# A conditioned transformer block on one core: four of six modulation sections become jobs of the first batch's units

## The chip, the cores and the metric

The kernel runs on one core of a Trainium2 chip. The metric is the device time of one execution in microseconds (us). A measurement is the median of several runs, and each kernel has one profiled execution besides, on which all rows below rest.

## What is computed

The reference, cut to what matters. There are 8 sequences (batches) of 512 rows with 576 features, 16 heads of 36, and one condition vector for each batch:

```python
mods = (silu(c) @ ada_w + ada_b)[:, None, :]        # 8 x 6*576
m0, m1, m2, m3, m4, m5 = split(mods, 6)
y = layer_norm(x) * (1 + m1) + m0
x = x + m2 * (attention(y, qkv_w, qkv_b) @ out_w + out_b)
y = layer_norm(x) * (1 + m4) + m3
x = x + m5 * (gelu(y @ w1 + b1) @ w2 + b2)
```

Sections 0 and 1 of `mods` (shift and scale) are wanted for the first q, k and v; section 2 for the first attention output, sections 3 to 5 only for the second half of the program. The bias of v passes through attention unchanged, so the kernel folds it into the output bias: `bias_o = bv @ wo + bo`.

## The kernel before

All five engines run programs written out by hand, which meet at semaphores. To keep float32 precision each operand is split in a high and a low part (`_hi`, `_lo`); a product is three matmuls for each piece of 128 features. The splitting is a copy on ACT and a subtraction on DVE or POOL.

The program has three parts. In the **prologue** the sections of `mods` are computed (`section`, L1513: for each half of 288 columns 5 matmuls, 10 passes on PE, from a piece of `ada_w` in `raw`), x of batch 0 is normalised (L1078) and turned (`transpose_y`, L452 to L454), modulated to y (`modulate`, L870 and L873, and `y_low`, L1083), and most of batch 0's q and k (chunks "P", `project`, L1421) and v ("V", `project_v`, L1450) are made. A chunk goes from SBUF to the DRAM tensor `qk_scr` and comes back as stacks `qs`, `ks`; with the first stack the row maxima of the first four heads are found (`scores` on PE, L1492; `max_of` on DVE, L1105), with three scores after each V. The negated maxima are turned on PE (L1501, "M"), copied by ACT and loaded as two more rows into `qs` (`load_neg`, L499).

In the **attention part** each batch has 32 units. A unit computes scores of half a head into `sct` on PE, the exponential on ACT (L979), their split on ACT, DVE and, for every second unit, half on POOL (`e_lo`, L782), the product with v on PE, and two scores for later maxima. A table (`unit_jobs`) gives each unit further jobs, which PE does inside it: "T" turns x of the next batch, "P" and "V" make its q, k and v, "X", "XT" and "Y" turn and project the attention output of the batch before, "M" turns maxima. Jobs use two PSUM banks (`mm`) in turn, in the order of the table, so a job waits until the job two before it has been read. The first batch has a table of its own ("first"). The **last part** is the second half of the block.

The order around the change, in the prologue:

- SP issues all loads on one queue: the condition, section 0, the bias of all sections, section 1, x, the q,k weights in two halves of 576 columns, small vectors. Then it stores each section of `mods` to DRAM as it is made and loads the next; after sections 0 and 1 it waits for both stores and gathers shift and scale of batch 0 back, one feature to a partition (`gather_mod`, into `modt`). It does so for every batch.
- PE: sections 0 and 1; five turns of x; section 2; chunks 0 to 2; section 3; the bias product (L1537); sections 4 and 5; chunks 3 to 6; six V products (`V_FIRST`) with the scores; M; chunk 7.
- ACT splits both halves of the q,k weights (`weights_high`, L900) before it modulates, those of v and wo after chunk 2; DVE subtracts (`weights_low`, L1164 and L1167). The tail of 64 features is stored twice, in the lower and upper partitions.
- POOL sets the ones rows of `ks` (L733) and the ones of `v_sb` after all sections are done, and makes `rstd` (`inverse_deviation`, L714 and L716).

Batch 1's x is loaded, its moments taken and normalised in units 2 to 7 of the first batch.

Of the kernel before, what the change touches and what calls it, by code (L numbers as in the profile page):

```python
# [25 lines left out]
H, HD = 16, 36  # L26
# [52 lines left out]

def unit_jobs(kind):  # L80
# [7 lines left out]
    put(0, "P", 0, NC - 1)  # L88
    if kind == "first":
        put(1, "V", 0, 1, 2)  # L90
        put(3, "V", 0, 1, 3)
        turns, chunks, values = (8, 9, 10, 11, 12), (14, 16, 18, 20, 23, 25, 27, 29), (19, 22, 24, 28)
    else:
        turns, chunks, values = (4, 5, 7, 8, 9), (11, 13, 16, 19, 23, 25, 27, 29), (17, 21, 24, 28)
        for t in range(NT):
            put(1 + t, "V", 0, 1, t)
# [24 lines left out]
def in_order(jobs):  # L121
# [50 lines left out]
SCORES_WITH_V = 3  # L172
# [4 lines left out]
LN_FIRST = {2: (0,), 3: (1,), 4: (2,), 5: (3,)}, {6: (0, 1), 7: (2, 3)}  # L177
# [34 lines left out]
def conditioned_block(nc, x, cond_t, wqk, bqk, wv, bv, wo, bo, w1, b1, w2, b2, ada_w, ada_b, out):  # L212
# [16 lines left out]
    modt = lay.tile("modt", [P, 2, NK])  # L229
# [37 lines left out]
    xt = lay.tile("xt", [P, NT, D])  # L267
    resid_tmp = lay.tile("resid_tmp", [P, D])
# [13 lines left out]
    lay.at = e_at  # L282
# [7 lines left out]
    cond_e = lay.tile("cond_e", [P, NK, B])  # L290
    cond_s = lay.tile("cond_s", [P, NK, B])
    bv_sb = lay.tile("bv_sb", [P, NK])
    bo_row = lay.tile("bo_row", [1, D])
    assert lay.at <= a_end <= nc.sbuf_usable_end, (lay.at, a_end)
    lay.at = v_at
    mod_row = lay.tile("mod_row", [B, 2, D])
    adab_sb = lay.tile("adab_sb", [B, 6, D])
    assert lay.at <= v_end
# [30 lines left out]
    assert lay.at <= e_at  # L329
# [46 lines left out]
    s_bo_full = sem("s_bo_full")  # L376
    s_bo_done = sem("s_bo_done")
    s_bo_out = sem("s_bo_out")
# [61 lines left out]
    def gather_mod(eng, section, b, done):  # L440

        src = mods[section:section + 2, b, :]
        for n in range(2):
            eng.dma_start(modt[:, n, 0:4], src[n, 0:4 * P].rearrange("(k p) -> p k", p=P)).then_inc(done, 16)
        tail = src[:, 4 * P:D].rearrange("s (p o) -> p s o", o=1)
        eng.dma_start(modt[0:TAIL, :, 4:5], tail).then_inc(done, 16)
        eng.dma_start(modt[TAIL:P, :, 4:5], tail).then_inc(done, 16)
# [22 lines left out]
    def _(sp):  # L470
# [68 lines left out]
        load_rows(sp, cond_sb, cond_t, s_cond_in)  # L539
        load_rows(sp, raw[0], ada_w[:, 0:D], s_ada[0])  # L540
        sp.dma_start(adab_sb[:, :, :].rearrange("p s d -> p (s d)"), ada_b.partition_broadcast(B)).then_inc(s_adab, 16)
        load_rows(sp, raw[1], ada_w[:, D:2 * D], s_ada[1])
        load_x(0, xn_in)
        for i in range(2):
            load_rows(sp, raw[2 + i], wqk[:, i * D:(i + 1) * D], s_rawk[i])
# [4 lines left out]
        sp.dma_start(bo_row[:, :], bo.rearrange("(o n) -> o n", o=1)).then_inc(s_small, 16)  # L550

        def next_section(s):

            sp.wait_ge(s_mod_row, 2 * s + 2)
            sp.dma_start(mods[s], mod_row[:, s % 2, :]).then_inc(s_mod_out[s % 2], 16)
            if s == 1:
                for i in range(2):
                    sp.wait_ge(s_mod_out[i], 16)
                gather_mod(sp, 0, 0, modt_in)
            if s + 2 < 6:  # L560
                load_rows(sp, raw[s % 2], ada_w[:, (s + 2) * D:(s + 3) * D], s_ada[s % 2])
# [19 lines left out]
        for c in range(3, 5):
            write_chunk(0, c)
        sp.wait_ge(s_const, 6)
        load_stack(0, 1, 0)
        load_stack(0, 1, 1)
        for c in range(5, NC - 2):
            write_chunk(0, c)
        load_neg(1, 0)
        write_chunk(0, NC - 2)

        def load_next(b):
# [3 lines left out]
            gather_mod(sp, 0, b, modt_in)  # L595
# [5 lines left out]
        def body(b, kind, ln=True):  # L601
            uses = body_uses(b, kind)
            if kind == "first":
                load_next(1)
# [1188 lines left out]
```

## Time and profile before

| | us |
|---|---|
| median of 3 runs (all: 2202.72, 2199.99, 2202.51) | 2202.51 |
| the profiled execution, its own time | 2200.64 |
| its span in the profile | 2198.8 |
| PE busy, share of the span | 2077.9, 95% |
| DVE, ACT, POOL busy | 1124.2, 1030.9, 434.6 |
| first exponential of batch 0 (end of the prologue) | 130.63 |
| first exponential of batch 1 | 265.36 |

The span runs from the first to the last instruction of the profile. Busy shares are means over stages with different limits; what a stage is limited by is read from a window of it and from the idle times that stand in brackets behind an instruction, with what ended them. A matmul in float32 counts as two records, so a group of 20 is 10 matmuls.

### The profile page before, as it was taken

The numbers are of one execution on the slowest core, as the hardware profiler recorded it, in microseconds if no ns is written. First come the engines' busy times: TensorE is split into PE (matmuls) and PEld (weight loads), VectorE is DVE, ScalarE is ACT, GpSimd is POOL, SyncE is SP. The second block draws the span as 40 slices with busy tenths as digits, with TensorE's granted clock in tenths as the row PEclk, the third lists the DMA queues.
The fourth block names the chain that finished last, engine by engine and source line by source line (L and its number), as shares of the span: only waits on it lengthen the run. The fifth ranks groups of instructions, "written<-read, shape, count | busy, mean of one in ns | idle before, by whom it ended". The sixth has DMA issues, their size and how long they took to land.

```text
span 2198.8 us, 29587 instructions
## 1 busy us (share of the span) xinstructions
PE 2077.9 (95%) x11676; PEld 1722.5 (78%) x11676; DVE 1124.2 (51%) x1955; ACT 1030.9 (47%) x1329; POOL 434.6 (20%) x411
## 2 busy tenths in 40 slices
PE   5888999999999999999986899999999999999998
PEld 2556778787787877878763898889889888988897
DVE  3377777778778777787787232221131212222212
ACT  2147576766767667676676223132222323232311
POOL 0012233333333332323235110101001010101010
PEclk8999999999999999999998899999999999999999
DMA  8523333343333443334461501002020202020100
GB/s 245 171 84 110 120 105 116 111 130 125 116 120 96 133 139 112 108 101 123 135 192 38 173 1 48 29 17 60 1 76 1 76 1 76 1 76 1 42 13 22
DMA packets 118127, 189.20 MB, mean 86 GB/s; under 512 B 33450, under 2 KB 33450, under 8 KB 117468
## 3 DMA queue, kind: packets, MB, share of 16 engines
q1 hardware_dynamic: 117092, 181.40, 26.4%
q10 hardware_dynamic: 896, 5.90, 0.8%
q8 instruction: 93, 1.52, 0.3%
q14 instruction: 46, 0.38, 0.1%
HBM read 129.99 MB, written 56.74 MB: 85 GB/s over the span
## 4 chain that ended last, share of the span: by engine, by line
PE 77%; DVE 7%; ACT 3%; issue 3%; POOL 1%; DMA 1%; SPq 0%; ACTq 0%; POOLq 0%
PE mm L1421 29%; PE pv L1729 9%; PE pv L1579 7%; PE sct L1732 6%; PE scs L1732 6%; PE mm L1450 4%; PE mm L1482 4%; PE scs L1492 4%; PE sct L1629 4%; DVE rowneg L1105 2%; DVE e_lo L1262 1%; PE mm L452 1%; PE pv L1589 1%; ACT e_hi L987 1%; DMA ks<-qk_scr 1%
## 5 line engine op out<-in xcount | busy, mean ns | idle before, releaser
L1347 DVE TENSOR_TENSOR h_lo<-g_f,h_hi 128x512 fp32r<-128x512 f32 x144 | 105.1, 730 | 690.0 <-ACT h_hi L1046 690.0
L1105 DVE TENSOR_REDUCE rowneg<-scs 128x1 f32<-128x512 f32 x512 | 345.9, 682 | 200.0 <-PE scs L1492 199.8
L1043 ACT ACTIVATE g_f<-mm,b_sb 128x512 f32<-128x512 f32 x144 | 99.1, 688 | 671.4 <-PE mm L1421 671.4
L979 ACT ACTIVATE e_f<-sct 128x1024 f32<-128x1024 f32 x256 | 260.4, 1017 | 122.9 <-PE sct L1629 119.9
L782 POOL TENSOR_TENSOR e_lo<-e_f,e_hi 128x512 fp32r<-128x512 f32 x128 | 169.4, 1323 | 693.3 <-ACT e_hi L987 693.2
L1421 PE MATMUL mm<-z_hi,w_hi 128*128 128x512 f32 x720 | 285.2, 396 | 2.5 <-DVE z_lo L1255 2.0
L1421 PE MATMUL mm<-z_lo,w_hi 128*128 128x512 f32 x720 | 284.3, 395 | 0.0
L1729 PE MATMUL pv<-w_piece,h_hi 128*128 128x256 f32 x1024 | 279.0, 281 | 0.5 <-DVE h_lo L1347 0.5
L987 ACT ACTIVATE e_hi<-e_f 128x1024 fp32r<-128x1024 f32 x256 | 270.9, 1058 | 7.2
L1262 DVE TENSOR_TENSOR e_lo<-e_f,e_hi 128x1024 fp32r<-128x1024 f32 (+1 forms) x256 | 259.4, 1013 | 8.0 <-ACT e_hi L987 7.7
L1492 PE MATMUL scs<-ks,qs 108*128 108x512 f32 x512 | 222.2, 438 | 22.9 <-DVE rowneg L1105 16.5
L1421 PE MATMUL mm<-z_hi,w_lo 128*128 128x512 f32 x576 | 227.7, 395 | 0.0
L1729 PEld LDWEIGHTS pv<-w_piece,h_hi 128*128 128x128 f32 x1024 | 192.3, 188 | 7.8 <-DVE h_lo L1347 2.5
L1579 PE MATMUL pv<-e_lo,v_sb 128*74 128x512 f32 x512 | 165.7, 404 | 16.8 <-DVE e_lo L1262 14.1
L1629 PE MATMUL sct<-qs,ks 110*128 110x512 f32 x512 | 164.6, 403 | 9.0 <-DMA qs<-negmax 4.9
L1579 PE MATMUL pv<-e_hi,v_sb 128*74 128x512 f32 x512 | 163.6, 401 | 1.5 <-ACT e_hi L987 1.5
L1421 PEld LDWEIGHTS mm<-z_hi,w_hi 128*128 128x128 f32 x720 | 135.4, 188 | 31.7 <-DVE z_lo L1255 5.0
L1421 PEld LDWEIGHTS mm<-z_lo,w_hi 128*128 128x128 f32 x720 | 135.4, 188 | 26.0
L714 POOL TENSOR_TENSOR rstd<-moments,eps_half 128x4 f32<-128x4 f32 x16 | 5.9, 368 | 735.0 <-DVE moments L1072 735.0
L1732 PE MATMUL sct<-w_piece,h_hi 128*128 128x320 f32 x512 | 146.0, 307 | 0.0
L1732 PE MATMUL scs<-w_piece,h_hi 128*128 128x320 f32 x512 | 145.5, 306 | 0.0
L1421 PE MATMUL mm<-y_hi,wqk_hi 128*128 128x512 f32 x360 | 142.9, 397 | 2.7 <-DVE dense L1090 1.1
(173 smaller groups left out, 4225.2 us busy)
## 6 DMA issues: line engine op xcount, KB each, us to landing
qk_scr<-dense SPq DMA_DIRECT2D x72, 512.0 KB, 3.1
qs<-qk_scr SPq DMA_DIRECT2D x192, 144.0 KB
ks<-qk_scr SPq DMA_DIRECT2D x192, 144.0 KB
xt<-in_x SPq DMA_DIRECT2D x36, 288.0 KB, 4.1
xn<-x SPq DMA_DIRECT2D x32, 288.0 KB, 6.7
xr<-x SPq DMA_DIRECT2D x32, 288.0 KB, 5.8
out_x<-xr SPq DMA_DIRECT2D x32, 288.0 KB, 2.1
res<-in_x SPq DMA_DIRECT2D x28, 288.0 KB, 6.4
```

The source lines that it names most:

```text
L782: pool.tensor_tensor(e_lo[:, 1, T:], e_f[:, 1, T:], f32(e_hi[:, 1, T:]), ALU.subtract).then_inc(elo_pool, 1)
L979: act.activation(e_f[:, unit % 2, :].rearrange("p (k t) -> p k t", k=2), sct[:, :, :], ACT.Exp, scale=SCALE).then_inc(sct_free, 1)
L987: act.activation(e_hi[:, unit % 2, :], e_f[:, unit % 2, :], ACT.Copy).then_inc(ehi_done, 1)
L1105: dve.tensor_reduce(rowneg[:, t, q * HQ + i:q * HQ + i + 1], scs[:, tile % 2, :], AX_X, ALU.max, negate=True).then_inc(scs_free, 1)
L1262: dve.tensor_tensor(e_lo[:, parity, cols], e_f[:, parity, cols], f32(e_hi[:, parity, cols]), ALU.subtract).then_inc(elo_done, 1)
L1347: dve.tensor_tensor(h_lo[:, j % 2, :], g_f[:, j % 2, :], f32(h_hi[:, j % 2, :]), ALU.subtract).then_inc(s["h_done"], 1)
L1421: last = pe.matmul(acc, w(k), y(k), start=(k == 0 and n == 0), stop=(k == NK - 1 and n == 1))
L1492: pe.matmul(scs[:, tile % 2, :], qs[q % 2][0:3 * HD, i, t * P:(t + 1) * P], ks[q % 2][0:3 * HD, i, :], start=True, stop=True).then_inc(scs ...
L1579: last = pe.matmul(pv[h % 2][0:VW, :], v_sb[:, 2 * pair + kk, h, :], e[:, unit % 2, kk * T:(kk + 1) * T], start=(pair == 0 and kk == 0 and ...
L1629: last = pe.matmul(sct[:, kk, :], ks[q % 2][:, h % HQ, kt * P:(kt + 1) * P], qs[q % 2][:, h % HQ, :], start=True, stop=True)
L1729: pe.matmul(pair, lhs[:, j % 2, toks], w2_part(j, rhs)[:, 0:YA], start=(j == 0 and n == 0 and t % 2 == 0), stop=(j == NJ - 1 and n == 2), ...
L1732: last = pe.matmul(y_own[t][:, 0:YB], lhs[:, j % 2, toks], w2_part(j, rhs)[:, YA:D], start=(j == 0 and n == 0), stop=(j == NJ - 1 and n == 2))
```

## The change

- **First queues.** SP's queue begins with sections 0 and 1 (without the second copy of the tail, and with only their biases), then the q,k weights; ACT's queue issues the condition and x of batch 0 before ACT computes anything. The loads of wv and wo go into the buffers of sections 0 and 1 as soon as PE has used these; x of batch 1 follows.
- **Shift and scale.** PE turns the rows of sections 0 and 1 with 12 small transposes (`turn_mods`) and ACT copies the result, for all 8 batches, into `modt` [128, 2, 5, 8]. `gather_mod` is gone from the attention part; the last part still gathers.
- **Later sections.** Sections 2 to 5 and the bias product become ten jobs "S" (one for each half) in units 5, 6, 10, 12, 14, 15, 18, 20, 22 and 26 of the first batch. POOL loads the halves of `ada_w` or `wo` into two buffers `half_sb`, reloading one when its job has run, loads the biases and stores the results.
- **Batch 0.** Chunk 7 and V(1,1) also move from the prologue into units; chunk 8 moves to unit 2; the turns, chunks and V jobs for batch 1 take the units that middle batches use (T at 4 instead of 8, chunk 2 at 16 instead of 18). Chunk 0 waits for y piece by piece. After the first V come no scores, after the next four V four each.
- **Batch 1's x** is normalised in the prologue, by DVE between chunks 2 and 4 and the first V.
- **Weights.** ACT splits the second q,k half after modulating, wv after chunk 0, wo after chunk 2; the subtractions for wv and wo go from DVE to POOL (`low_rows`), one after each memset of `ks`.

The diff, cut to its core:

```diff
+S_UNITS = (5, 6, 10, 12, 14, 15, 18, 20, 22, 26)
...
+    turns, chunks, values = (4, 5, 7, 8, 9), (11, 13, 16, 19, 23, 25, 27, 29), (17, 21, 24, 28)
     if kind == "first":
-        put(1, "V", 0, 1, 2)
+        put(0, "P", 0, NC - 2)
+        put(1, "V", 0, 1, 1)
+        put(2, "P", 0, NC - 1)
+        put(3, "V", 0, 1, 2)
         put(3, "V", 0, 1, 3)
-        turns, chunks, values = (8, 9, 10, 11, 12), (14, 16, 18, 20, 23, 25, 27, 29), (19, 22, 24, 28)
...
+    if kind == "first":
+        for n, unit in enumerate(S_UNITS):
+            put(unit, "S", n)
...
-V_FIRST = [(0, t) for t in range(NT)] + [(1, 0), (1, 1)]
-PROLOGUE = ([("T", k) for k in range(NK)] + [("P", 0, c) for c in range(NC - 2)]
-            + [("V", 0) + v for v in V_FIRST] + [("M", 0), ("P", 0, NC - 2)])
+V_FIRST = [(0, t) for t in range(NT)] + [(1, 0)]
+PROLOGUE = ([("T", k) for k in range(NK)] + [("P", 0, c) for c in range(5)]
+            + [("V", 0) + v for v in V_FIRST] + [("P", 0, 5), ("M", 0), ("P", 0, 6)])
...
-SCORES_WITH_V = 3
+SCORES_WITH_V = (0, 4, 8, 12, 16)
...
+        load_section(0)
+        load_section(1)
+        sp.dma_start(mod_row[:, :, :].rearrange("p s d -> p (s d)"), ada_b[0:2 * D].partition_broadcast(B)
+                     ).then_inc(s_adab, 16)
         for i in range(2):
-            load_rows(sp, raw[2 + i], wqk[:, i * D:(i + 1) * D], s_rawk[i])
+            load_rows(sp, raw[i], wqk[:, i * D:(i + 1) * D], s_rawk[i])
...
-        next_section(0)
-        next_section(1)
         for i, w in enumerate((wv, wo)):
-            sp.wait_ge(s_w_hi, i + 1)
-            sp.wait_ge(s_w_lo, 2 * i + 2)
+            sp.wait_ge(s_mod_full, 2 * i + 2)
             load_rows(sp, raw[2 + i], w, s_rawk[2 + i])
...
+        load_next(1)
...
+        def low_rows(n):
+
+            dst, hi = ((wv_lo, wv_hi), (wo_lo, wo_hi))[n]
+            r = raw[2 + n]
+            pool.wait_ge(s_w_hi, 3 + n)
+            pool.wait_ge(s_const, 6 + n)
+            pool.tensor_tensor(dst[:, :, :], r[:, 0:4, :], f32(hi[:, 0:4, :]), ALU.subtract).then_inc(s_v_lo, 1)
+            pool.wait_ge(s_v_lo, 2 * n + 1)
+            pool.tensor_tensor(hi[TAIL:P, 4, :], r[TAIL:P, 4, :], f32(hi[TAIL:P, 4, :]), ALU.subtract
+                               ).then_inc(s_v_lo, 1)
+
+        pool.wait_ge(s_w_hi, 2)
+        pool.wait_ge(s_w_lo, 4)
+        pool.wait_ge(s_const, 5)
+        pool.memset(f32(ks[0][96:3 * HD + 2, :, :]), 1.0).then_inc(s_const, 1)
+        low_rows(0)
...
+        pool.memset(f32(ks[1][96:3 * HD + 2, :, :]), 1.0).then_inc(s_const, 1)
+        pool.wait_ge(s_const, 7)
+        inverse_deviation(2, var_done, rstd_done)
+        low_rows(1)
+        pool.wait_ge(s_modt, 1)
+        load_half(0)
+        load_half(1)
...
+                    for n, at in enumerate(S_UNITS):
+                        if unit == at + 1 and n + 2 < len(S_UNITS):
+                            pool.wait_ge(mm_full, uses.full(("S", n)))
+                            load_half(n + 2)
...
+        load_rows(act, cond_sb, cond_t, s_cond_in)
+        for t in range(NT):
+            act.dma_start(xt[:, t, :], x[0, t * P:(t + 1) * P, :]).then_inc(xn_in, 16)
...
+        def late_section(n, uses):
+
+            job = ("S", n)
+            bank = uses.bank(job)
+            bank_free(uses, job)
+            pe.wait_ge(s_half[n % 2], 32 * (n // 2) + 32)
+            m = B if n < 8 else 1
+            for k in range(NK):
+                rows = P if k < NK - 1 else TAIL
+                lhs = cond_s[0:rows, k, :] if n < 8 else bv_sb[0:rows, k:k + 1]
+                last = pe.matmul(mm[bank][0:m, 0:HALF], lhs, half_sb[n % 2][0:rows, k, :],
+                                 start=(k == 0), stop=(k == NK - 1))
+            last.then_inc(mm_full, 1)
+
+        def turn_mods():
+
+            pe.wait_ge(s_mod_row, 4)
...
+                    last = pe.transpose(dst, mod_row[:, s, at:at + P], ident[0:B, 0:B])
...
```

Three places where the order of instructions moves. The first is DVE in the prologue, from the low part of y to the first V. Before:

```order
L1083 TENSOR_TENSOR y_lo<-y_f,y_hi 128x512 x5
L1157 SCALAR_TENSOR_TENSOR mod_row<-scs,adab_sb 8x288 x2
L1090 SCALAR_TENSOR_TENSOR dense<-mm,bqk_sb,dense 128x512 x3
L1164 TENSOR_TENSOR wv_lo<-raw_95,wv_hi 128x2304
L1167 TENSOR_TENSOR wv_hi<-raw_95,wv_hi 64x576
L1164 TENSOR_TENSOR wo_lo<-raw_96,wo_hi 128x2304
L1167 TENSOR_TENSOR wo_hi<-raw_96,wo_hi 64x576
L1157 SCALAR_TENSOR_TENSOR mod_row<-scs,adab_sb 8x288 x2
L1197 TENSOR_TENSOR bo_row<-pv,bo_row 1x288 x2
L1157 SCALAR_TENSOR_TENSOR mod_row<-scs,adab_sb 8x288 x4
L1090 SCALAR_TENSOR_TENSOR dense<-mm,bqk_sb,dense 128x512 x4
L1097 TENSOR_TENSOR v_sb<-mm,v_sb 128x8x36
```

And in the change, the end of the same stretch, from the low parts of chunks 3 and 4 to the second group of maxima:

```order
L1147 SCALAR_TENSOR_TENSOR dense<-mm,bqk_sb,dense 128x512 x2
L1135 TENSOR_SCALAR xt<-xt,moments,rstd 128x576 x4
L1154 TENSOR_TENSOR v_sb<-mm,v_sb 128x8x36 x2
L1162 TENSOR_REDUCE rowneg<-scs 128x1 x4
L1154 TENSOR_TENSOR v_sb<-mm,v_sb 128x8x36
L1162 TENSOR_REDUCE rowneg<-scs 128x1 x4
```

The sections' rows and the weights of v and wo have left DVE; the four normalising instructions for batch 1 (L1135) now stand ahead of the low part of the first V.

The second place is POOL from `rstd` of batch 0 to the first `e_lo`. Before:

```order
L714 TENSOR_TENSOR rstd<-moments,eps_half 128x4
L716 TENSOR_TENSOR rstd<-rstd,eps_half 128x4
L733 MEMSET ks_85 14x2048
L733 MEMSET ks_87 14x2048
L737 MEMSET v_sb 128x64x2
L782 TENSOR_TENSOR e_lo<-e_f,e_hi 128x512 x3
```

In the change:

```order
L767 MEMSET ks_85 14x2048
L759 TENSOR_TENSOR wv_lo<-raw_95,wv_hi 128x2304
L761 TENSOR_TENSOR wv_hi<-raw_95,wv_hi 64x576
L771 MEMSET ks_87 14x2048
L712 TENSOR_TENSOR rstd<-moments,eps_half 128x4
L714 TENSOR_TENSOR rstd<-rstd,eps_half 128x4
L759 TENSOR_TENSOR wo_lo<-raw_96,wo_hi 128x2304
L761 TENSOR_TENSOR wo_hi<-raw_96,wo_hi 64x576
L733 DMA half_sb_99<-in_ada_w 128x4x288
L734 DMA half_sb_99<-in_ada_w 64x288
```

POOL's second `rstd` (batch 1) stands between the subtractions for wv and those for wo, and the first half sections are loaded after both.

The third is ACT from the last modulated piece to the first V, in the change:

```order
L952 ACTIVATE wqk_hi<-raw_94 128x5x576 [waits s_rawk1]
L905 ACTIVATE dense<-mm,bqk_sb 128x512 [waits dense_out0,mm_full,s_small]
L952 ACTIVATE wv_hi<-raw_95 128x2880 [waits s_rawk2]
L905 ACTIVATE dense<-mm,bqk_sb 128x512 [waits dense_out1,mm_full]
L905 ACTIVATE dense<-mm,bqk_sb 128x512 [waits dense_out0,mm_full]
L952 ACTIVATE wo_hi<-raw_96 128x2880 [waits s_rawk3]
```

The second half of the q,k weights stood ahead of the modulation, and now comes after it and ahead of chunk 0.

## Rows read from the trace of the kernel before

**Rows 1.** The page's heading row.
```profile
span 2198.8 us, 29587 instructions
```

**Rows 2.** Busy time by stretch (us, engines with instructions, granted clock, DMA share, GB/s).
```profile
0.00:25.00 25.00, 13.36 (x40) 3.28 (x40) 5.99 (x19) 1.52 (x2) 1.34 (x10) 1.00 0.89 248
...
25.00:51.70 26.70, 12.66 (x45) 6.14 (x45) 12.65 (x15) 11.91 (x12) 0.79 (x1) 0.62 0.86 255
...
84.60:97.60 13.00, 13.00 (x57) 10.44 (x56) 1.95 (x3) 1.38 (x2) 3.83 (x3) 1.00 0.64 199
...
130.60:265.40 134.80, 118.98 (x567) 86.75 (x566) 104.63 (x186) 89.76 (x109) 30.85 (x34) 0.95 0.34 106
...
265.40:400.20 134.80, 131.78 (x738) 106.06 (x736) 105.40 (x189) 94.10 (x118) 44.31 (x44) 1.00 0.39 120
```

**Rows 3.** PE in order of time (start, us, instruction, [idle before <- releaser]).
```profile
11.18 13.36 PE L1513 MATMUL scs<-raw,cond_s 128*8 128x288 f32 x40 [11.18 <-DMA raw<-in_ada_w]
...
61.44 5.30 PE L1513 MATMUL scs<-raw,cond_s 128*8 128x288 f32 x20
...
66.67 5.28 PE L1537 MATMUL pv<-raw,bv_sb 128*1 128x288 f32 x20
...
124.23 0.60 PE L1501 MATMUL mm<-ident,neg_pair 128*8 128x128 f32 x4 [1.87 <-DVE neg_pair L1116]
...
221.29 0.79 PE L1492 MATMUL scs<-ks,qs 108*128 108x512 f32 x1 [5.42 <-DMA ks<-qk_scr]
```

**Rows 4.** ACT in order of time.
```profile
25.49 2.60 ACT L900 ACTIVATE wqk_hi<-raw 128x2880 fp32r<-128x2880 f32 x1 [21.21 <-DMA raw<-in_wqk]
...
39.72 0.78 ACT L870 ACTIVATE y_f<-mm,modt 128x512 f32<-128x512 f32 x1 [6.63 <-DMA modt<-mods]
...
130.63 1.03 ACT L979 ACTIVATE e_f<-sct 128x1024 f32<-128x1024 f32 x1 [1.87 <-PE sct L1629]
...
265.36 1.03 ACT L979 ACTIVATE e_f<-sct 128x1024 f32<-128x1024 f32 x1 [1.43 <-PE sct L1629]
...
270.76 1.01 ACT L979 ACTIVATE e_f<-sct 128x1024 f32<-128x1024 f32 x1
...
274.46 1.03 ACT L979 ACTIVATE e_f<-sct 128x1024 f32<-128x1024 f32 x1 [1.21 <-PE sct L1629]
```

**Rows 5.** DVE in order of time.
```profile
28.13 2.56 DVE L1164 TENSOR_TENSOR wqk_lo<-raw,wqk_hi 128x2304 fp32r<-128x2304 f32 x1 [0.26 <-ACT wqk_hi L900]
...
46.68 0.69 DVE L1083 TENSOR_TENSOR y_lo<-y_f,y_hi 128x512 fp32r<-128x512 f32 x1 [0.81 <-ACT y_hi L873]
...
103.25 1.96 DVE L1105 TENSOR_REDUCE rowneg<-scs 128x1 f32<-128x512 f32 x3
...
107.19 1.97 DVE L1105 TENSOR_REDUCE rowneg<-scs 128x1 f32<-128x512 f32 x3
```

**Rows 6.** DVE, the normalising line L1078 late in the first batch.
```profile
256.53 0.57 DVE L1078 TENSOR_SCALAR xt<-xt,moments,rstd 128x576 f32<-128x576 f32 x1
...
264.65 0.96 DVE L1078 TENSOR_SCALAR xt<-xt,moments,rstd 128x576 f32<-128x576 f32 x1
```

**Rows 7.** POOL in order of time.
```profile
24.76 1.03 POOL L716 TENSOR_TENSOR rstd<-rstd,eps_half 128x4 f32<-128x4 f32 x1
...
84.92 3.67 POOL L733 MEMSET ks<- 14x2048 f32 x2 [59.13 <-PE scs L1513]
...
264.01 1.29 POOL L782 TENSOR_TENSOR e_lo<-e_f,e_hi 128x512 fp32r<-128x512 f32 x1 [4.92 <-ACT e_hi L987]
...
265.26 0.65 POOL L745 TENSOR_TENSOR attn<-o_sum,rden 128x144 f32<-128x144 f32 x1
...
325.55 1.43 POOL L757 TENSOR_TENSOR res<-res,c_sb 128x576 f32<-128x576 f32 x1
```

**Rows 8.** SP's DMA issues in order of time.
```profile
13.35 4.14 SPq L459 DMA_DIRECT2D raw<-in_wqk  x1
...
125.48 1.35 SPq L499 DMA_DIRECT2D qs<-negmax  x2
```

More of the change, by code:

```diff
@@ L375, in conditioned_block @@
     s_mod_out = [sem(f"s_mod_out{i}") for i in range(2)]
-    s_bo_full = sem("s_bo_full")
-    s_bo_done = sem("s_bo_done")
-    s_bo_out = sem("s_bo_out")
+    s_half = [sem(f"s_half{i}") for i in range(2)]
+    s_bias_in = [sem(f"s_bias_in{i}") for i in range(2)]
+    s_modt_full = sem("s_modt_full")
+    s_modt = sem("s_modt")
+    s_v_lo = sem("s_v_lo")
     s_w_hi = sem("s_w_hi")
@@ L594, in load_next @@
             load_x(b, xn_in)
-            gather_mod(sp, 0, b, modt_in)
+        load_next(1)
+        for c in range(3):
+            write_chunk(0, c)
+        sp.wait_ge(s_const, 6)
+        load_stack(0, 0, 0)
+        write_chunk(0, 3)
+        load_stack(0, 0, 1)
+        write_chunk(0, 4)
+        sp.wait_ge(s_const, 7)
+        load_stack(0, 1, 0)
+        load_stack(0, 1, 1)
+        write_chunk(0, 5)
+        load_neg(1, 0)
+        write_chunk(0, 6)
         def neg_rows(b, q):
@@ L662, in body @@
                 load_stack(b + 1, 1, 1, b * UN + 24)
+            if kind == "first":
+                sp.wait_ge(s_mod_out[0], 48)
+                sp.wait_ge(s_mod_out[1], 32)
         body(0, "first")
@@ L724, in _ @@
                            base=0, pattern=[[-1, P]], channel_multiplier=1).then_inc(s_const, 1)
+        pool.wait_ge(s_const, 4)
+        pool.memset(f32(v_sb[:, :, :, 2 * HD:VW]), 1.0).then_inc(s_const, 1)
         inverse_deviation(1, var_done, rstd_done)
[L726 to L733 removed]
@@ L734, in _, with load_half @@
-        pool.wait_ge(s_const, 6)
-        for i in range(2):
-            pool.wait_ge(s_mod_out[i], 48)
-        pool.memset(f32(v_sb[:, :, :, 2 * HD:VW]), 1.0).then_inc(s_const, 1)
+        def load_half(n):
+            s, half = divmod(n, 2)
+            at = (s + 2) * D + half * HALF
+            src = ada_w[:, at:at + HALF] if s < 4 else wo[:, half * HALF:(half + 1) * HALF]
+            tile = half_sb[n % 2]
+            pool.dma_start(tile[:, 0:4, :], src[0:4 * P, :].rearrange("(k p) n -> p k n", p=P)).then_inc(s_half[n % 2], 16)
+            pool.dma_start(tile[0:TAIL, 4, :], src[4 * P:D, :]).then_inc(s_half[n % 2], 16)
@@ L936, in modulate_b @@
                 act.wait_ge(sems_b["h_done"], b * NJ + k - 1)
-            act.activation(g_f[:, k % 2, :], mm[T_BANK[k]][:, :], ACT.Identity, bias=modt[:, 0, k:k + 1],
-                           scale=modt[:, 1, k:k + 1]).then_inc(sems_b["ztmp_done"], 1)
+            act.activation(g_f[:, k % 2, :], mm[T_BANK[k]][:, :], ACT.Identity, bias=modt[:, 0, k, 0:1],
+                           scale=modt[:, 1, k, 0:1]).then_inc(sems_b["ztmp_done"], 1)
             act.wait_ge(sems_b["ztmp_done"], b * NK + k + 1)
@@ L1287, in body @@
                         times_m2(b - 1, job, uses)
+                    elif job[0] == "S":
+                        late_half(job[1], uses)
                 if unit > 0 or kind != "first":
@@ L1294, in body @@
                 maximum(tiles[:1])
-                for batch, (first, then) in (((1, LN_FIRST),) if kind == "first" else ()) + (
-                        ((b + 2, LN_NEXT),) if kind != "last" and ln else ()):
-                    for t in first.get(unit, ()):
-                        moments_of(batch, xt, xn_in, chain, var_done, t)
-                    for t in then.get(unit, ()):
-                        normalise(batch, xt, rstd_done, xhat_done, t)
+                if kind != "last" and ln:
+                    for t in LN_NEXT[0].get(unit, ()):
+                        moments_of(b + 2, xt, xn_in, chain, var_done, t)
+                    for t in LN_NEXT[1].get(unit, ()):
+                        normalise(b + 2, xt, rstd_done, xhat_done, t)
                 if kind == "last":
```

288 lines of the change are left out of this document (133 added, 155 removed).

## Prediction

> **What bounds the kernel now.** I read the busy shares by stretch first, then each engine in order of time up to the first exponential, then the same engines in the first batch's units. The heading gives a span of 2198.8 us [rows 1]; the execution itself took 2200.64 us, 1.87 below the median of the three runs (2202.51). The sums below are made against that execution.
>
> By stretch, the kernel has three faces [rows 2]. In a middle batch PE is busy 131.78 of 134.80 us: PE sets the pace. The body of the first batch takes the same 134.80 us, but PE is busy only 118.98 of it and the granted clock is 0.95, so work can be laid into it. Ahead of that stand 130.63 us before the first exponential of scores [rows 4], in which PE mostly waits: 13.36 us busy in the first 25, then 12.66 in 26.70, at a granted clock of 0.62.
>
> In the prologue three things show. PE waits 11.18 us for the first section [rows 3]. The modulation of y begins only at 39.72, after 6.63 us in which ACT waits for the gathered shift and scale [rows 4], because these travel through DRAM. And PE later computes three more sections and the bias product, 5.30 us each at full clock [rows 3], before chunk 3 of q and k, since the program places them there; a fourth section stands ahead of chunk 0. The bias and section products amount to ten halves of 2.65 us, 26.5 us, that no score needs.
>
> **The change, prologue.** All dates are us from the start of the span.
>
> *To y.* The load of section 0 now heads SP's queue, but 1.2 MB of x comes beside it on ACT's queue. The DMA engines are full there (share 0.89 over the first 25 us, 248 GB/s) [rows 2], so the two share what there is: 1.33 + 1.18 MB at that rate are 10 us. Section 0 can start between 8 (it gets most) and 12 (even sharing, late start); I take 10.3, nearer the old 11.18. The Trainium skill, page DMA: Bandwidth & Descriptors, section Issuing engines are not separate DMA queues, says that a second issuing queue saves only issue time, since all queues run on the same 16 engines; by it section 0 would start at 11.2 and the sum would be 0.9 us worse. Both sections take 13.36 us as before: 23.7. DVE adds the bias (about 0.5), PE turns the two rows with 12 small transposes (four transposes took 0.60 [rows 3], so 1.8; bounds 0.6 to 3.5), ACT copies the table (0.3), the first transpose of x costs about 0.7: modulation starts at 27.0. The SP round trip of two stores and four gathers is gone. The first half of the q,k weights is needed by ACT ahead of the table: it landed at 25.49 behind 1.5 MB that is gone or later now; about 21 + 2.60 us [rows 4] is 23.6, just in time. If it is 3 us late, all that follows is 3 us late. From the first modulation to the last y_lo took 7.65 us (39.72 to 46.68 + 0.69) [rows 4, 5]: y is done at 34.7, against 47.37.
>
> *Chunks.* Four chunks took 13.00 us, 3.25 each [rows 2]. Chunk 0 now follows y piece by piece and ends near 35.2, then 38.4 and 41.7. The second weight half goes through ACT after y (2.60) and through DVE after chunk 0's low part (2.56 [rows 5] and about 0.8 for the tail): 41.4. Chunk 3 waits for DVE's low part of chunk 1 until 42.2 and ends at 45.4, chunk 4 at 48.7. The transfers to DRAM and back (0.5 MB a chunk, 0.9 MB half a stack, 3.5 us at 250 GB/s) fit: chunk 2 is written by 47, the first half stack is in by 53.
>
> *The weights of v, now on POOL.* POOL starts when 41.4 is reached: a memset of 1.84 (half of 3.67), then the subtraction over 2304 columns. POOL took 1.29 us for 512 columns and 1.43 for 576 [rows 7]: 5.2 by the slope, 5.7 by four times 576; I take 5.5, and 1.43 for the tail. The weights are ready at 50.2, and the first V product starts there, 1.5 us after chunk 4.
>
> *What I expect to be late next.* DVE must normalise the next batch's x (four instructions, about 0.5 each) ahead of the low part of the first V. It waits for POOL's rstd, which comes after the second memset (52.0) and 1.3 us of add and power (1.03 for the latter [rows 7]): 53.3. But POOL's next instruction is the same long subtraction for wo. In the rows of before a normalising instruction that starts while POOL subtracts takes 0.96 instead of 0.57 us: it started at 264.65, POOL's e_lo ran from 264.01 for 1.29 to 265.30, and it ended at 265.61 [rows 6, 7]. It sat out the POOL instruction, and did its work in the 0.31 us after. POOL's next one, begun at 265.26, took 0.65, so they take turns. Here POOL's instruction lasts 5.5 us, to 58.8; one normalising instruction passes, the tail's 1.43 comes between, and DVE is free at 62.2 instead of 55.5. PE has issued V0, V1 and two scores by 54.5 and then needs a row maximum, which DVE does after both low parts: 63.8 instead of 57.0. That is 6.8 us, and PE stands idle for 9 us, at which I expect the lower clock, as in the 0.62 of the stretch from 25: 2.5 us more (bounds 0 and 5).
>
> *To the first exponential.* One V with three scores has a period of 3.94 us (103.25 to 107.19); a maximum is 0.65 [rows 5], so with four scores 4.6. After the first maximum: 1.0 for the pair of scores, three periods (13.8), 2.5 for the clock: 81.1. Chunk 5 3.25, the maxima 0.60, ACT's and DVE's steps, write of chunk 5: the maxima rows are issued near 86.4. From their issue to the exponential before it was 130.63 - 125.48 = 5.15 [rows 4, 8]. So 91.5 against 130.63: **39.1 us less**. The price of the load of wv, wo and the next x inside this is taken as nothing: they are behind the q,k weights on SP, some 4 MB at 250 GB/s, done by 42, before anyone waits.
>
> **The change, first batch.** It gains ten S jobs, one chunk (3.25) and one V, and its turns, chunks and V jobs move to the units of a middle batch. So I start from the middle batch: 134.80, less eight output products and one V of about 1.8 each (a unit with a chunk takes 5.40, with a V 3.70 [rows 4], the rest of a unit about 2), less six turns of attention (0.6 to 1.1 each, 5 in all), plus 26.5 + 3.25: 143.3. Some light units are paced by DVE, whose busy time was 104.63 in the first batch too [rows 2]; I add 4. The wait of 5.42 us for a stack [rows 3] should go, as chunk 2 comes two units earlier. **147, 12.2 more**; bounds 134.8 (all S jobs fall into idle time) and 166.5 (134.80 + 26.5 + 3.25 + 1.9, nothing hidden). S halves are loaded by POOL; no row shows its issue cost: at least nothing, at most SP's slowest, 4.14 us [rows 8], twice per job. I take about 1 us, hidden behind POOL's idle time (busy 30.85 of 134.80). The removed gathers of later batches are worth nothing where PE has 3 us idle in 134.80.
>
> Sum: 2200.64 - 39.1 + 12.2 = 2173.7; runs lie a little above the profiled one: **2174**.
>
> **Rivals.**
> 1. *DVE and POOL don't collide* (DVE's four instructions pass before POOL takes its turn). For it: only short POOL instructions were seen. Against: rows 6 and 7 show turns. 9.3 us better: 2165.
> 2. *The S halves come late.* POOL waits for a job's end before it reloads a buffer, and the fifth half is wanted two units after. If each of the eight reloads costs PE 2.5 us, 20 us: 2194. Against: two units are 9 us and the half is 0.66 MB. The Trainium skill, page SBUF — State Buffer, section SBUF: two separate sides, says that POOL writes its own descriptors and is shut out while DVE runs some kinds of instruction; no row of before shows a DMA issued by POOL. That would add at most DVE's longest such instruction to each reload.
> 3. *Nothing is hidden in the first batch* (166.5): 2200.64 - 39.1 + 31.7 = 2193. For it: the middle batch has only 3 us idle. Against: the first batch had 15.8.
> 4. *Slower than before.* POOL's DMA issues are as slow as SP's slowest (4.14 each, 8.3 a job) and stand between its e_lo halves, for which PE's product waits; with eight jobs, each some 5 us late, that is 40 us: 2214. It decides when a job costs over 3.4 us (26.9 / 8). Against: POOL is idle over three quarters of the body.
> 5. *The front doesn't move as said*: section or weight loads come later by some 10 us through the shared engines: 2184.
>
> **How the numbers follow.** Forecast 0.50; rival 1 0.22; 2 0.07; 3 0.07; 4 0.05; 5 0.09. A measurement here tells about 0.2% (4.4 us) from no change. Faster by more than that are the forecast and rivals 1 and 5 entirely and most of 2 and 3: 0.92; within it 0.03, slower 0.05. The range takes rival 1 less 7 us for the body's lower side and reaches over rival 5 to 2189: 2158 to 2189, leaving out 2, 3 and 4.
>
> **What would show it.** Right: modulation near 27 and no gather ahead of it; the first V near 50; a POOL subtraction of over 5 us with normalising instructions stretched behind it and a PE gap of about 9 us after the second V; first exponential near 91; a first batch of about 147 us with PE near 140 busy and no stack wait in unit 22. Wrong: a first exponential near 82 (rival 1), PE waits for half_sb in the body (rival 2), waits of products for POOL's e_lo (rival 4), or a modulation after 35 (rival 5).

## The result, and the profile after

The changed kernel takes 2177.14 us, median of four runs (2176.73 to 2185.64), against 2202.43 us beside it: ratio 0.9897, 95% interval 0.9872 to 0.9922. Two later series of the same kernel gave 0.9886 (0.9863 to 0.9908) and 0.9882 (0.9862 to 0.9902). The forecast was 2174, range 2158 to 2189. The kernel before took 2202.4 to 2206.6 us in the four comparisons below, so ratios and traces are compared, not times alone.

The profiled execution took 2185.64 us, the longest of its four. The page's heading and first rows (busy us, share of the span, instructions) answer to [rows 1]; PE's busy time is 5.3 us more than before, POOL's 31.9 more:

```profile
span 2183.9 us, 29587 instructions
...
PE 2083.2 (95%) x11688; PEld 1728.8 (79%) x11688; DVE 1121.9 (51%) x1951; ACT 1031.1 (47%) x1330; POOL 466.5 (21%) x445
```

ACT in order of time gives the dates that cut the span. The first row is the condition's exponential. The second is the first exponential of scores, which answers to the one at 130.63 in [rows 4]; the other two start the second and third batch.

```profile
8.14 0.24 ACT L947 ACTIVATE cond_e<-cond_sb 128x40 f32<-128x40 f32 x1 [2.04 <-DMA cond_sb<-in_cond_t]
...
86.76 1.03 ACT L1036 ACTIVATE e_f<-sct 128x1024 f32<-128x1024 f32 x1 [0.21 <-PE sct L1694]
...
238.66 1.02 ACT L1036 ACTIVATE e_f<-sct 128x1024 f32<-128x1024 f32 x1 [2.18 <-PE sct L1694]
...
375.03 1.03 ACT L1036 ACTIVATE e_f<-sct 128x1024 f32<-128x1024 f32 x1 [1.44 <-PE sct L1694]
```

Cut in this way, with two more profiles of the changed kernel beside it (they belong to the experiments):

| us | before | after | second | third |
|---|---|---|---|---|
| to the first exponential | 130.63 | 86.76 | 88.15 | 87.18 |
| first batch | 134.73 | 151.90 | 150.57 | 152.64 |
| batches 2 to 7 | 809.07 | 817.20 | 813.32 | 817.01 |
| batch 8 and the last part | 1124.37 | 1128.04 | 1126.76 | 1122.47 |
| span | 2198.8 | 2183.9 | 2178.8 | 2179.3 |

So 42 to 44 us are won ahead of the first exponential, 16 to 18 go back in the first batch, and 4 to 8 more in six batches in which nothing was to change. The last part lies between 1.9 us below and 3.7 above the one before; in other profiles below it takes up to 1131.4, and no run explains that.

Most of the gain lies between the modulation and the first V: 60.46 us before (39.72 to 100.18), 22.74 after (25.76 to 48.50). The first V of the kernel before:

```profile
100.18 0.37 PE L1450 MATMUL mm<-wv_hi,y_hi 128*128 128x288 f32 x1 [2.54 <-DVE dense L1090]
```

In that stretch PE had four sections and the bias product to do, 5.24 to 5.30 us each, 26.4 together, and two chunks of 3.25 that now come behind the first V. This share is read from the dates: no run below puts the sections back into the prologue.

By stretch (columns as in [rows 2]), the first 25 us now move 290 GB/s at a DMA share of 0.97 (248 and 0.89 before). The first batch has PE busy for 144.60 of 151.90 us (118.98 of 134.80 before):

```profile
0.00:25.00 25.00, 14.13 (x53) 4.15 (x54) 9.01 (x24) 4.14 (x4) 2.35 (x11) 1.00 0.97 290
...
86.80:238.70 151.90, 144.60 (x693) 96.29 (x692) 103.72 (x185) 90.97 (x111) 43.80 (x56) 0.99 0.42 128
```

PE in order of time, the front. Section 0 starts at 9.32 (11.18 in [rows 3]), released by the condition's product on DVE and not by its own load. The turning of shift and scale takes 0.8 us from 24.12. The fourth row is the first V; the last is the place that the prediction named, PE idle for 7.91 us:

```profile
9.32 8.02 PE L1569 MATMUL scs<-raw,cond_s 128*8 128x288 f32 x20 [9.32 <-DVE cond_s L1204]
17.27 5.30 PE L1569 MATMUL sct<-raw,cond_s 128*8 128x288 f32 x20
24.12 0.44 PE L1595 MATMUL pv<-ident,mod_row 8*128 8x8 f32 x5 [1.55 <-DVE mod_row L1210]
...
48.50 0.40 PE L1508 MATMUL mm<-wv_hi,y_hi 128*128 128x288 f32 x1 [1.31 <-POOL wv_hi L761]
...
61.04 1.40 PE L1550 MATMUL scs<-ks,qs 108*128 108x512 f32 x2 [7.91 <-DVE rowneg L1162]
```

POOL and DVE at that place. POOL's subtraction for wo runs from 51.65 to 56.72; DVE's four normalising instructions begin at 51.71, 0.06 us later, and take 7.95 us together, where 0.57 each is their length alone [rows 6]. The last fence has these four one by one:

```profile
51.65 5.07 POOL L759 TENSOR_TENSOR wo_lo<-raw,wo_hi 128x2304 fp32r<-128x2304 f32 x1
56.79 1.49 POOL L761 TENSOR_TENSOR wo_hi<-raw,wo_hi 64x576 fp32r<-64x576 f32 x1
```
```profile
51.71 7.95 DVE L1135 TENSOR_SCALAR xt<-xt,moments,rstd 128x576 f32<-128x576 f32 x4 [3.02 <-POOL rstd L714]
```
```profile
51.71 5.32 DVE L1135 TENSOR_SCALAR xt<-xt,moments,rstd 128x576 f32<-128x576 f32 x1 [3.02 <-POOL rstd L714]
56.95 1.65 DVE L1135 TENSOR_SCALAR xt<-xt,moments,rstd 128x576 f32<-128x576 f32 x1
58.52 0.57 DVE L1135 TENSOR_SCALAR xt<-xt,moments,rstd 128x576 f32<-128x576 f32 x1
59.01 0.65 DVE L1135 TENSOR_SCALAR xt<-xt,moments,rstd 128x576 f32<-128x576 f32 x1
```

The first ends at 57.03, 0.31 us behind the subtraction; the second ends at 58.60, 0.32 behind POOL's tail, which ends at 58.28; the other two follow at nearly their own length.

PE in the first batch: a half of a section comes 1.15 us late in unit 15, and the wait for the next batch's stack in unit 22, which was to go, is still there with 1.98 us (5.42 in [rows 3]):

```profile
158.09 2.68 PE L1584 MATMUL mm<-half_sb,cond_s 128*8 128x288 f32 x10 [1.15 <-DMA half_sb<-in_ada_w]
...
192.78 0.50 PE L1550 MATMUL scs<-ks,qs 108*128 108x512 f32 x1 [1.98 <-DMA ks<-qk_scr]
```

### The profile page after: what moved, and what is told of

Read it like the earlier page. It is cut to its first block, busy times and chain, and to the rows that moved or that the text cites. A ratio compares the mean times of both kernels' runs of the same rounds, so it can differ in the third digit from the quotient of the medians.

```text
span 2183.9 us, 29587 instructions
## 1 busy us (share of the span) xinstructions
PE 2083.2 (95%) x11688; PEld 1728.8 (79%) x11688; DVE 1121.9 (51%) x1951; ACT 1031.1 (47%) x1330; POOL 466.5 (21%) x445
## 4 chain that ended last, share of the span: by engine, by line
PE 77%; DVE 8%; issue 5%; ACT 3%; DMA 3%; POOL 3%; SPq 1%; ACTq 0%; POOLq 0%
PE mm L1478 29%; PE pv L1796 9%; PE pv L1644 6%; PE sct L1799 6%; PE scs L1799 6%; PE mm L1508 4%; PE mm L1540 4%; PE scs L1550 4%; PE sct L1694 3%; DMA ks<-qk_scr 2%; DVE rowneg L1162 2%; DVE e_lo L1316 1%; PE mm L469 1%; PE pv L1654 1%; SPq L508 1%
```

## The experiments

**1. The same kernel profiled again.** No edit.

> The changed kernel as it is, profiled once more. Its first profiled execution took 2185.64 us, 8.5 us above its other three runs (2176.73 to 2177.3), and the excess stood in batches 1 to 6 (137.64 and 136.76 us for two of them, against 134.85 in the same places before) and in the last part. Theory: that belongs to the one execution, so a second profile shows batches of 135 to 136 us and about 2177 in all. Rival: the change lengthens the middle batches itself (other order of transfers on SP's queue), and the second profile shows 137 us again.

2179.95 us (2174.64 to 2180.61). Neither side holds as put: no batch reached 137 us this time, but the six together took 813.3 against 809.07, and 817.0 in a third profile. Of the 2.8, 1.9 and 1.9 us that batches 4, 6 and 7 gained in the first profile, 1.5 lie in one unit each. Two windows of that profile show it, the same unit of the third and the fourth batch:

```profile
400.63:406.24 5.61, 4.53 (x29) 3.83 (x30) 4.07 (x10) 2.94 (x6) 0.00 (x0) 1.00 0.01 4
535.92:543.06 7.14, 6.05 (x29) 5.20 (x30) 4.07 (x10) 2.93 (x5) 0.00 (x0) 0.76 0.01 3
...
538.00:540.50 2.50, 2.50 (x12) 2.35 (x12) 0.59 (x1) 0.00 (x0) 0.00 (x0) 0.50 0.00 0
```

The work is the same; the granted clock is 0.76 in place of 1.00, and 0.50 within the products (third row, inside the second window), the lower of its two levels, 1.2 GHz. PE's idle time in front of these products was the same, 1.46 and 1.47 us:

```profile
401.71 0.40 PE L1540 MATMUL mm<-wo_hi,ax_hi 128*128 128x288 f32 x1 [1.46 <-DVE axt_lo L1184]
...
537.01 0.40 PE L1540 MATMUL mm<-wo_hi,ax_hi 128*128 128x288 f32 x1 [1.47 <-DVE axt_lo L1184]
```

So these are spells at the lower level behind a short idle time of PE, which does not always bring them. They come in other places in every profile of the changed kernel; the one profile of the kernel before has none in batches 2 to 7.

**2. POOL's long subtraction kept apart from the normalising.**

```diff
         inverse_deviation(2, var_done, rstd_done)
+        pool.wait_ge(xhat_done, 2 * NT)
         low_rows(1)
```

> POOL waits for the end of all eight normalising instructions of batch 1 before it starts the long subtraction for wo, and changes nothing else. Theory (DVE and POOL take turns at one port, so that DVE's four instructions of 7.95 us sit out POOL's 5.07 us): the four take about 2.05 us as for batch 0, the idle time of PE ahead of its third pair of scores falls from 7.91 to about 2, the low granted clock after it (0.50 to 0.60) goes, the first exponential comes near 79 instead of 86.76, and the time falls by 7 to 8 us, to about 2169. Rival (the arrival of the stack or the row maxima hold that place in any case, or the later wo weights do): the four get short, but the time falls by less than 2 us.

2172.91 us, ratio 0.986 (0.9837 to 0.9884), 7.0 us below experiment 1. The four instructions are back at their own length, PE's idle time is 2.24 us, and the first exponential comes at 81.24. DVE, then PE:

```profile
52.74 2.05 DVE L1136 TENSOR_SCALAR xt<-xt,moments,rstd 128x576 f32<-128x576 f32 x4 [2.70 <-POOL rstd L714]
```
```profile
49.52 0.40 PE L1509 MATMUL mm<-wv_hi,y_hi 128*128 128x288 f32 x1 [0.99 <-POOL wv_hi L761]
...
56.18 1.10 PE L1551 MATMUL scs<-ks,qs 108*128 108x512 f32 x2 [2.24 <-DVE rowneg L1163]
```

From the first V to the first exponential it takes 31.72 us (49.52 to 81.24), against 38.26 in the first profile (48.50 to 86.76) and 38.27 in the second (49.88 to 88.15): the collision costs 6.5 us. That was shown by taking it away. What was expected of the clock failed: it falls here too, behind the 2.24 us. The V that starts at 57.12 reaches its scores at 60.07, 2.95 us later; the next one, at full clock, needs 1.85 (62.80 to 64.65). In the changed kernel that V took 3.36 (62.23 to 65.59).

**3. A fifth of the section work.** Each S job does only the first of its five products; the other four are left out, all loads and stores stay.

```diff
-                last = pe.matmul(mm[bank][0:m, 0:HALF], lhs, half_sb[n % 2][0:rows, k, :],
-                                 start=(k == 0), stop=(k == NK - 1))
+                if k == 0:
+                    last = pe.matmul(mm[bank][0:m, 0:HALF], lhs, half_sb[n % 2][0:rows, k, :],
+                                     start=True, stop=True)
```

> Each S job of the first batch does only the first of its five steps of products, so that modulation sections 2 to 5 and the bias product hold a fifth of their sum: 10 x 2.12 = 21.2 us of PE work are left out, while all loads and stores stay. Theory (PE sets the pace of the first batch, which is why it takes 151.9 us instead of 134.73): the time falls by 15 to 20 us. Rival (the sections lie in PE's idle time as the 15.8 us idle of the batch before let hope, and the batch is longer for waits): it falls by 5 us or less.

2166.02 us, 13.9 below experiment 1. The first batch took 138.20 us (first exponentials at 86.81 and 225.01), 12.4 to 14.4 less than in the three profiles of the changed kernel. This lies between the two, nearer the theory: of the 21.2 us left out, 58 to 68% came back.

```profile
86.80:225.00 138.20, 126.79 (x613) 90.77 (x613) 103.22 (x183) 91.23 (x110) 44.08 (x56) 0.98 0.47 139
```

Unit by unit (from exponential to exponential), units 12, 18, 20 and 26 gave back 2.02 to 2.05 of 2.12 us each; units 5, 6 and 10 only 1.59, 1.48 and 1.24; unit 22, where the stack is late, became 1.05 us longer (7.80 to 8.85). PE waits there 3.79 us for the stack in place of 1.98, and another 2.25 in unit 14 (0.34 before):

```profile
182.41 0.67 PE L1550 MATMUL scs<-ks,qs 108*128 108x512 f32 x1 [3.79 <-DMA ks<-qk_scr]
```

So of what did not come back, 3.7 us went into longer waits for stacks, and 2.0 stayed in units 5, 6 and 10.

**4. Shift and scale through DRAM again, for batch 0.**

```diff
+        sp.wait_ge(s_mod_row, 4)
+        for s in range(2):
+            sp.dma_start(mods[s], mod_row[:, s, :]).then_inc(s_trip, 16)
+        sp.wait_ge(s_trip, 32)
+        for n in range(2):
+            sp.dma_start(modt0[:, n, 0:4], mods[n, 0, 0:4 * P].rearrange("(k p) -> p k", p=P)).then_inc(s_trip, 16)
...
+            if b == 0 and k == 0:
+                act.wait_ge(s_trip, 96)
```

> Shift and scale of batch 0 go through DRAM again: SP stores both rows, waits, and gathers them into a table of batch 0, from which ACT modulates; all else stays, the turn on PE too. Theory (the trip was what the modulation waited for): the modulation starts at 35 to 39 instead of 25.76 and the time grows by 9 to 13 us. Rival (the front is held by the weights of q, k and v anyway): it grows by 3 us or less.

2191.23 us, ratio 0.9944 (0.9926 to 0.9963), 11.3 above experiment 1. ACT waits 13.18 us for the gather and modulates at 38.29, the first exponential comes at 99.89:

```profile
38.29 0.78 ACT L933 ACTIVATE y_f<-mm,modt 128x512 f32<-128x512 f32 x1 [13.18 <-DMA modt<-mods]
```

The trip is on the path with nearly its full length. A little under half of the change's net gain (24.3 us in this comparison) is this part.

**5. The condition on SP's queue.**

```diff
+        load_rows(sp, cond_sb, cond_t, s_cond_in)
         load_section(0)
...
-        load_rows(act, cond_sb, cond_t, s_cond_in)
```

> The five small loads of the condition move from ACT's queue back to the head of SP's; x stays on ACT's. Theory (section 0 began at 9.32 because the condition, behind ACT's own start, reached its exponential only at 8.14): the exponential comes earlier by 1 to 2 us, section 0 then waits for its load and starts near 8 to 9, and the front gains at most 1 us. Rival (the load of section 0 is pushed back by as much as it stands behind the condition on SP): no gain or 0.5 us lost. Neither can be told by the time alone, the front's rows decide.

2182.34 us, ratio 0.9881 (0.9854 to 0.9908): no change. ACT takes the condition's exponential at 5.62 in place of 8.14, but now section 0 waits for its own load, and starts later:

```profile
10.88 7.69 PE L1569 MATMUL scs<-raw,cond_s 128*8 128x288 f32 x20 [10.88 <-DMA raw<-in_ada_w]
```

The modulation starts at 25.94 (25.76, 26.52 and 25.43 in the three profiles of the changed kernel). The rival holds.

**6. The stack ahead of chunk 3's write on SP's queue.**

```diff
-                write_chunk(b + 1, 3)
                 load_stack(b + 1, 0, 0, b * UN + 16)
+                write_chunk(b + 1, 3)
```

> SP issues the first half of the next batch's stack ahead of the write of chunk 3, not behind it, in every batch that has a next one. Theory (SP's queue is in order, so the stack's load sat behind a write that waits for chunk 3, and unit 22 of the first batch waits 1.2 to 2.0 us for it): that wait goes, unit 22 takes about 5.4 instead of 7.2 to 7.8 us, the first batch's body falls by about 2 us, the middle batches' by nothing to 0.7. Rival (the load is late because the S halves take the DMA engines at that time): the wait stays.

2171.22 us, ratio 0.9845 (0.9819 to 0.987), 11.1 below experiment 5 on the same chip. PE has no wait in unit 22 any more, the unit takes 5.59 us, the first batch 148.82 (86.74 to 235.56). The later batches gained as well: 810.0 us for the six, PE's waits for a stack in them sum to 1.4 us (2.3, 2.0 and 3.0 in the three profiles of the changed kernel), and this profile has none of the slow spells in those six. So the waits taken away make up some 3 of the 11.1 us: 1.4 to 2.0 in unit 22 and 0.6 to 1.6 later. SP's queue shows why; in the changed kernel (first fence) the stack's rows are issued at 182.49, behind a write that waits for chunk 3, here (second) at 178.02, ahead of it:

```profile
168.01 14.21 SPq L491 DMA_DIRECT2D qk_scr<-dense  x2
182.49 1.59 SPq L508 DMA_DIRECT2D qs<-qk_scr  x3
```
```profile
167.90 0.39 SPq L491 DMA_DIRECT2D qk_scr<-dense  x1
178.02 1.12 SPq L508 DMA_DIRECT2D qs<-qk_scr  x3
```

The half in unit 15 still waits 1.17 us. That the spells are gone because of this edit is not shown: it is one profile.

**7. One load queue.**

```diff
+        load_rows(sp, cond_sb, cond_t, s_cond_in)
         load_section(0)
...
+        load_x(0, xn_in)
         for i in range(2):
             load_rows(sp, raw[i], wqk[:, i * D:(i + 1) * D], s_rawk[i])
...
-        load_rows(act, cond_sb, cond_t, s_cond_in)
-        for t in range(NT):
-            act.dma_start(xt[:, t, :], x[0, t * P:(t + 1) * P, :]).then_inc(xn_in, 16)
```

> Nothing is loaded by ACT's queue: condition, section 0, section 1 and its bias, then x, then the weights of q and k on SP's queue alone. Theory (all queues share the same 16 engines, which are full in the first 25 us, so order of bytes matters and the number of queues doesn't): section 0 starts earlier by about 1 us, x and the first weight half come at about the same time as before or 1 to 2 us later, and the first exponential moves by less than 2 us. Rival (the second queue adds rate or saves SP's issue time): the first exponential comes 4 us or more later.

2181.3 us, ratio 0.9883 (0.9864 to 0.9902), the changed kernel's own. Section 0 starts at 9.48, now released by its load. The first 25 us move 277 GB/s at a DMA share of 0.90:

```profile
0.00:25.00 25.00, 13.03 (x40) 3.21 (x40) 8.00 (x24) 4.12 (x3) 2.35 (x11) 1.00 0.90 277
```

The first weights come at 21.22 in place of 19.89, the modulation starts at 27.59, the first exponential comes at 89.35, 1.2 to 2.6 later than in the changed kernel's profiles. The 1.2 is the fairer figure, since in the second profile the turning of shift and scale ran at half clock as it does here (0.67 us for 0.44). The second queue is worth that much in the trace and nothing that the time resolves. Section 0 comes at 9.48 although it stands behind the condition, as it did before (11.18); what is gone is the second copy of its tail and the bias of four sections behind it, and no run takes these apart. In experiment 5, with x beside it on ACT's queue, it came at 10.88.

**8. Three edits together, with the condition moved.** Experiments 2, 5 and 6, and the sixth section job a unit later:

```diff
-S_UNITS = (5, 6, 10, 12, 14, 15, 18, 20, 22, 26)
+S_UNITS = (5, 6, 10, 12, 14, 16, 18, 20, 22, 26)
```

> Together: POOL's subtraction for wo waits for the normalising instructions (lock_apart), the stack's first half ahead of chunk 3's write (stack_first), the condition on SP's queue (cond_sp), and the sixth S job in unit 16 instead of 15, so that its half has a unit more to land. Theory: first exponential near 80, first body near 147 (no wait for a half or for the stack), 2168 us in all, against 2178 for the change. Rival (the waits in the body are only the first of several that end together, so that the next one takes their place): body 150 as in lock_apart, 2171.

2169.36 us, ratio 0.9832 (0.9811 to 0.9852). First batch 147.76, first exponential 81.77; section 0 waits for its load until 11.72.

**9 and 10. The changed kernel a third time, and the best version** (experiments 2 and 6 and the moved job, condition on ACT's queue), on one chip.

> The changed kernel as it is once more, beside best2 on one chip, as the yardstick for it: first exponential at 86.8 to 88.2, first body 150.6 to 151.9, ratio to the kernel before 0.986 to 0.990.

> As best, but with the condition on ACT's queue again, since on SP's queue section 0 waited for its own load until 10.88 and 11.72. Theory: the modulation starts near 25.8 to 26.5 as in the change, the first exponential comes at 80 to 81.3, the first body takes 147 to 148, and the time lies 9 to 11 us below the changed kernel's. Rival (the waits taken away come back elsewhere): less than 6 us below it.

2181.07 us, ratio 0.9882 (0.9862 to 0.9902), and 2168.0 us, ratio 0.9822 (0.98 to 0.9844): 13.1 us below the changed kernel, somewhat more than expected, and 38.6 below the kernel before. The third profile's first batch, 152.64, is 0.7 above what was expected of it. In the best version the first exponential comes at 81.51, the first batch takes 147.55, and PE waits in it for no half and 0.2 us for a stack. The dates, and the window of that batch:

```profile
81.51 1.02 ACT L1037 ACTIVATE e_f<-sct 128x1024 f32<-128x1024 f32 x1 [0.22 <-PE sct L1695]
...
229.06 1.03 ACT L1037 ACTIVATE e_f<-sct 128x1024 f32<-128x1024 f32 x1 [1.46 <-PE sct L1695]
```
```profile
81.50:229.10 147.60, 143.58 (x695) 95.94 (x694) 102.96 (x183) 90.89 (x111) 43.85 (x56) 1.00 0.43 130
```

The third profile of the changed kernel repeats the 7.95 us of the normalising line (columns: count, shortest/median/longest in ns, first and last start):

```profile
L1135 DVE TENSOR_SCALAR xt<-xt,moments,rstd x4: 568/1150/5312, 52.1 to 59.4; 128x576 f32<-128x576 f32 x4
```

## Why the prediction was right, point by point

The time and the sign came out as forecast, 3.1 us above 2174. Errors of opposite sign stand behind that: in the first two profiles of the changed kernel the front was 4.7 and 3.4 us better than forecast, the first batch 4.9 and 3.6 worse, the six batches behind it, put at nothing, 8.1 and 4.3 worse, and the last part 3.7 and 2.4. That the median comes out so near is partly luck.

- *To y.* Forecast 27.0 for the modulation, measured 25.76. Section 0 was put at 10.3 and started at 9.32; the releaser was not the load, as the step assumed, but the condition, which reaches ACT's exponential only at 8.14. The turning was put at 1.8 us and took 0.8, within its bounds. That the DRAM trip ended the wait is shown by experiment 4.
- *The two queues.* The sentence on the Trainium skill (DMA: Bandwidth & Descriptors, Issuing engines are not separate DMA queues) would have had section 0 at 11.2. Experiment 7 has one queue and 9.48. So the 11.2 does not follow from the number of queues; which of the bytes taken away brought section 0 forward stays open. On what a second queue is worth, the trace agrees with the page within the 1.2 to 2.6 us above.
- *Weights of v.* First V forecast 50.2, measured 48.50, released by POOL's tail as said; the subtraction was put at 5.5 and took 5.19.
- *DVE behind POOL.* Forecast 8.9 us for the four instructions (53.3 to 62.2) and 9 us idle on PE; measured 7.95 and 7.91. Experiment 2 shows the cause: apart, 2.05 and 2.24. The turns read from [rows 6, 7] are there in the order of the prediction: the first instruction sits out POOL's 5.07, the second the tail, and the last two pass behind it. The Trainium skill (SBUF — State Buffer, Who interferes with whom) states an exclusive lock between these two engines for whole instructions. The trace agrees, with 5.32 against 0.57 us. Rival 1 falls.
- *The clock.* The term of 2.5 us was too large and partly on the wrong cause. The V behind the idle time took 3.36 us at half clock in place of 1.85, 1.5 more; and 2.24 us of idle time still brought the clock down, so the collision's removal gives back 6.5 us and not the 9.3 of rival 1.
- *First exponential.* Forecast 91.5, measured 86.76: 1.7 from the first V, 1.0 from the four instructions, 1.1 from the last step (82.74 to 86.76 is 4.02 for 5.15), the rest from clock and periods.
- *First batch.* Forecast 147, measured 150.6 to 152.6. **The step that failed here is that the stack's wait "should go, as chunk 2 comes two units earlier".** SP's queue is served in order, and ahead of the stack's load stands the write of chunk 3, not of chunk 2; with the two exchanged (experiment 6) the batch is 1.7 to 3.8 us shorter, 1.4 to 2.0 of it this wait. A second, of 1.0 to 1.4 us, is rival 2 in small: one half of ten was late, the sixth, which is wanted three units after its buffer came free. With both gone the batch takes 147.55. That this is the forecast's 147 is partly luck: the sum held a guess of 4 us for light units, which no run took apart.
- *Removed gathers worth nothing in later batches.* The batches became 4 to 8 us longer in sum. The rows name two sorts of pieces: waits for the stack in unit 22 and slow spells of the clock. The stack is behind the same write there; in the third profile PE waits up to 1.06 us for it:

```profile
610.30 0.49 PE L1550 MATMUL scs<-ks,qs 108*128 108x512 f32 x1 [1.06 <-DMA ks<-qk_scr]
```

With the stack ahead (experiments 6 and 10) the six take 810.0 and 809.9, near the 809.07 before, with 1.4 and 0.4 us of stack waits (0.5 before) and none and one of the slow spells; in experiment 8, which has that edit too, 812.6 with 0.9 us of such waits and two slow spells. Why the changed kernel has these waits and spells and the one profile of the kernel before nearly none stays open: no run took the removed gathers apart, and the same idle time of PE, 1.08 us ahead of the third batch, is followed by half clock in the third profile of the changed kernel (first row) and by full clock before (second):

```profile
373.27 0.50 PE L1550 MATMUL scs<-ks,qs 108*128 108x512 f32 x1 [1.08 <-DVE rowneg L1162]
```
```profile
397.85 0.50 PE L1492 MATMUL scs<-ks,qs 108*128 108x512 f32 x1 [1.08 <-DVE rowneg L1105]
```

- *Rivals 3, 4 and 5.* About a third of the section work is hidden or traded for a longer stack wait (experiment 3), so it isn't nothing; POOL's issue takes about 0.8 and 0.55 us for a half, and no wait for POOL stands among PE's waits in the first batch; the weights and sections were not late.

## What to carry to other kernels

When a load is late, read what stands ahead of it in its issuing queue and what that entry waits for; an exchange of two lines took 11.1 us off here, of which the waits themselves explain some 3. Before giving a long elementwise instruction to POOL, look at what DVE does in the same microseconds: let it wait for DVE's short ones. Work moved into a stage in which PE is idle for 12% of the time still cost about two thirds of its length: units that PE paces gave back 2.02 to 2.05 of 2.12 us when it was left out, and the largest idle time of PE before, 5.42 of some 15.8 us, was a wait for the stack in one unit.

## What the runs showed of the hardware

- A normalising instruction of 0.57 us on DVE lasted 5.32 beside one of 5.07 on POOL, while POOL's own was not longer than the one for wv beside DVE's statistics (5.19), and those statistics kept their 0.41 to 0.45 us beside it. Not all DVE instructions are shut out.
- A half of a section's weights issued by POOL kept POOL for 0.82 and 0.53 us:

```profile
145.46 0.82 POOL L733 DMA_DIRECT2D half_sb<-in_ada_w  x1
...
146.27 0.53 POOL L734 DMA_DIRECT2D half_sb<-in_ada_w  x1
```

(from experiment 2). The 4.14 in [rows 8], which the prediction took as its upper bound, was one of SP's long issues; its issues for sections 0 and 1 took 0.45 to 0.74 each in the changed kernel.
- In one place PE came earlier and its clock took the gain back. In the second profile of the changed kernel section 1 ended 0.8 us earlier than in the first, PE idled 2.27 in place of 1.55 us for the bias, and the turning then ran at half clock (0.67 for 0.44 us), so the modulation came 0.8 us later:

```profile
24.06 0.67 PE L1595 MATMUL pv<-ident,mod_row 8*128 8x8 f32 x5 [2.27 <-DVE mod_row L1210]
```
